# Bringing the first left piece of chunk zero in two transfers

### What does this kernel compute?

```python
def layer(x, W, Wr, A, B, bias, language):      # E = 8 experts, rank R = 16, D = 512
    logits = x @ Wr.T                           # the first layer adds 5.0 at the language's expert
    gates = softmax over the two largest logits, zero elsewhere
    h = einsum('td,erd->ter', x, A)
    return x @ W.T + bias + 2.0 * einsum('ter,eor,te->to', h, B, gates)

out = x + layer2(layer1(x))                     # layer1 has no bias
```

### What does the change do?

The left piece of chunk 0 with 256 columns (`s0`, columns 0 to 255) is brought in two transfers of 128 columns, and ScalarE casts each by itself. The high-by-high products of block 0 wait for the first cast, those of block 1 for the second. The low part of the 256 columns is still one operation on VectorE, which now waits for both casts. The other 256 columns of the chunk are the third transfer on the sync queue, with the third cast.

```diff
--- before.py
+++ after.py
@@ -171,7 +171,7 @@
 
 
         wm_in = [sem(f"wm_in{k}") for k in range(KC)]
-        s0_in = [sem("s0_a_in"), sem("s0_b_in")]
+        s0_in = [sem("s0_a_in"), sem("s0_b_in"), sem("s0_c_in")]
         m0_in = [sem("m0_a_in"), sem("m0_b_in")]
         late_in = sem("late_in")
         ar_in, b2_in, bias_in, ids_in = sem("ar_in"), sem("b2_in"), sem("bias_in"), sem("ids_in")
@@ -207,11 +207,15 @@
         stored = sem("stored")
 
         S0_CUT = 2 * P
-        s0_cols = ((0, S0_CUT), (S0_CUT, S_EARLY))
+        s0_cols = ((0, P), (P, S0_CUT), (S0_CUT, S_EARLY))
+        s0_lows = ((0, S0_CUT), (S0_CUT, S_EARLY))
         m0_cols = tuple((S_EARLY + lo, S_EARLY + hi) for lo, hi in FOLD_HALVES)
 
         def pieces_to(k):
             return k + 2
+
+        def s_highs_to(k):
+            return k + 3
 
         X_ORDER = (0, 2, 1, 3)
         A11 = 2
@@ -429,12 +433,12 @@
                 dve.wait_ge(m0_in[h], 16)
                 m_split(0, a, b, h + 1)
                 if h == 0:
-                    s_low(0, *s0_cols[0], 1)
-            s_low(0, *s0_cols[1], 2)
+                    s_low(0, *s0_lows[0], 2)
+            s_low(0, *s0_lows[1], 3)
             for k in range(1, KC):
                 dve.wait_ge(wm_in[k], 16)
                 m_split(k, S_EARLY, S_EARLY + M_COLS, pieces_to(k))
-                s_low(k, 0, S_EARLY, pieces_to(k))
+                s_low(k, 0, S_EARLY, s_highs_to(k))
             dve.wait_ge(late_hi_done, 1)
             nc.vector.tensor_tensor(late_lo[:, :, :], late_f[:, :, :], late_hi[:, :, :].bitcast(F32),
                                     ALU.subtract).then_inc(late_lo_done, 1)
@@ -725,8 +729,8 @@
 
             here, later = range(S0_CUT // P), range(S0_CUT // P, KC)
             pe.wait_ge(m_hi_done, 1)
-            pe.wait_ge(s_hi_done, 1)
             for b in here:
+                pe.wait_ge(s_hi_done, b + 1)
                 folding(b, 0, False, False, True, False, (0,))
             pe.wait_ge(m_lo_done, 1)
             for b in here:
@@ -734,7 +738,7 @@
             pe.wait_ge(s_lo_done, 1)
             for b in here:
                 folding(b, 0, True, False, False, False, (0,))
-            pe.wait_ge(s_hi_done, 2)
+            pe.wait_ge(s_hi_done, 3)
             for b in later:
                 folding(b, 0, False, False, True, False, (0,))
             pe.wait_ge(m_hi_done, 2)
@@ -751,7 +755,7 @@
             for b in later:
                 folding(b, 0, True, False, False, False)
             for k in range(1, KC):
-                pe.wait_ge(s_hi_done, pieces_to(k))
+                pe.wait_ge(s_hi_done, s_highs_to(k))
                 pe.wait_ge(m_hi_done, pieces_to(k))
                 if k < KC - 1:
                     for b in range(KC):
```

### What did one profiled run look like?

How to read it: one execution, slowest core, us unless ns; L and a number is a source line. 1 busy time by engine, 2 the same in 40 slices (tenths; PEclk the granted TensorE clock), 3 DMA queues, 4 the chain that set the end, 5 groups by cost and what they waited for, 6 DMA issues and landing times.

```text
span 70.1 us, 1147 instructions
## 1 busy us (share of the span) xinstructions
PE 66.7 (95%) x414; PEld 65.3 (93%) x414; DVE 58.6 (84%) x135; ACT 29.5 (42%) x54; POOL 22.4 (32%) x21
## 2 busy tenths in 40 slices
PE   5999999999999999999999999999999999999950
PEld 5999999999999999999999999999999999788940
DVE  1069999996799999999999996998999987789760
ACT  0633466309990839989995400083300102300000
POOL 4000000799999993000000000000000005999700
PEclk9999999999999999999999999999999999999999
DMA  0799999976000000000000000000000000009974
GB/s 0 188 386 421 415 422 389 431 264 252 4 0 0 0 0 0 0 9 0 5 0 0 0 0 0 0 0 0 0 0 9 0 0 0 5 0 376 372 275 174
DMA packets 3989, 7.71 MB, mean 110 GB/s; under 512 B 528, under 2 KB 1808, under 8 KB 3984
## 3 DMA queue, kind: packets, MB, share of 16 engines
q1 hardware_dynamic: 3696, 7.31, 27.1%
q10 hardware_dynamic: 288, 0.33, 1.5%
HBM read 5.54 MB, written 2.10 MB: 109 GB/s over the span
## 4 chain that ended last, share of the span: by engine, by line
PE 95%; DVE 1%; issue 0%
PE ps L782 43%; PE ps L718 26%; PE ps L811 18%; PE ps L695 4%; PE ps L806 2%; PE ps L698 1%; DVE x_f L689 1%
## 5 line engine op out<-in xcount | busy, mean ns | idle before, releaser
L284 POOL TENSOR_TENSOR b_lo<-b_f,b_hi 128x512 fp32r<-128x512 f32 x1 | 1.3, 1286 | 31.7 <-DVE turn_f L575 31.7
L782 PE MATMUL ps<-t_hi,wm_hi 128*128 128x392 f32 x24 | 8.3, 345 | 0.0
L782 PE MATMUL ps<-t_lo,wm_hi 128*128 128x392 f32 x24 | 8.2, 341 | 0.0
L782 PE MATMUL ps<-t_hi,wm_lo 128*128 128x392 f32 x24 | 8.2, 341 | 0.0
L718 PE MATMUL ps<-wm_hi 128*128 128x256 f32 (+1 forms) x32 | 6.5, 327 | 0.0
L718 PE MATMUL ps<-wm_lo,wm_hi 128*128 128x256 f32 (+1 forms) x32 | 6.3, 320 | 0.0
L274 POOL TENSOR_TENSOR wm_f<-x_f 128x512 f32<-128x512 f32 x2 | 2.6, 1308 | 11.1 <-DMA x_f<-xt 11.1
L718 PE MATMUL ps<-wm_hi,wm_lo 128*128 128x256 f32 (+1 forms) x32 | 6.1, 312 | 0.0
L676 DVE TENSOR_TENSOR x_f<-ps,x_f 128x512 f32<-128x512 f32 x7 | 4.7, 690 | 1.2 <-PE ps L811 1.1
L718 PEld LDWEIGHTS ps<-wm_hi,wm_lo 128*128 128x128 f32 x32 | 5.5, 196 | 0.0
L782 PE MATMUL ps<-r_hi,x_hi 128*128 128x392 f32 x16 | 5.5, 341 | 0.0
(11 more groups left out here) (112 smaller groups left out, 184.9 us busy)
## 6 DMA issues: line engine op xcount, KB each, us to landing
x_f<-xt SPq DMA_DIRECT2D x4, 512.0 KB, 9.3
out<-x_f SPq DMA_DIRECT2D x7, 256.0 KB, 2.1
wm_f<-wm SPq DMA_DIRECT2D x3, 580.0 KB, 5.8
c_f<-ar SPq DMA_DIRECT2D x1, 272.0 KB, 8.6
wm_f<-s SPq DMA_DIRECT2D x2, 128.0 KB, 3.3
turn_f<-s_late SPq DMA_DIRECT2D x1, 256.0 KB, 6.9
bias_all<-bias SPq DMA_DIRECT2D x1, 256.0 KB, 10.4
b_f<-b SPq DMA_DIRECT2D x1, 256.0 KB, 10.0
```

The costliest lines, as they stand in the source:

```text
L284: nc.gpsimd.tensor_tensor(b2_lo[:, :], b2_f[:, :], b2_hi[:, :].bitcast(F32), ALU.subtract).then_inc(b2_lo_done, 1)
L782: mm = nc.tensor.matmul(ps[:, bank, 0:SIDE], left(low_x, t, c), right(low_r, c), start=(clears and c == 0 and n == 0), stop=(c == 1 and n ...
```

### How fast was the old version?

| what | before |
|---|---|
| median of 3 runs | 71.74 us (71.71 to 72.13) |
| the profiled execution's own time | 71.94 us |
| its span | 70.1 us |
| TensorE matmul busy | 66.7 us (95%) |
| VectorE busy | 58.6 us (84%) |
| ScalarE busy | 29.5 us (42%) |
| share of TensorE in the chain that ended last | 95% |

### Faster or slower?

The kernel now needs 0.79% more time.

Over 13 runs each the kernel before took 72.03 us in the median and the changed one 72.64 us. The ratio is 1.0079, with a 95% interval of 1.0050 to 1.0108; on 72.03 us that is 0.57 us slower (0.36 to 0.78). Some executions (2 of 13 of the changed kernel, none of 13 of the kernel before, 3 of 13 and 7 of 12 of the last two experiments) keep TensorE's products at half rate for some microseconds longer and end 1.5 us or more later; the ratios leave them out, but the profiled executions of the last two experiments are such ones, and their starts alone are read here.

The account below looks back on a forecast made before the run. The prediction took the start of TensorE's unbroken stretch, 5.49 us, as the bound. To 71.74 us it added 0.2 us for the later landing and about nothing for the earlier cast: 71.94 us, range 71.70 to 72.30 us.

Parts of the forecast that it names:

- The call of within 1%: Whole kernel: the changed time stays within 1% of the time before, chance 0.93.
- TensorE sets the end, and what counts is when its unbroken stretch begins: TensorE: busy without a gap after 5.49 us, with 95% of the last chain; only that start matters.
- The earlier first cast gains nothing on the path: Start of chunk 0: first product also needs VectorE's right cast, ending 4.01 us; gain about nothing.
- One more issue costs 0.43 us at the queue: Sync queue: the third issue moves the rest of the left chunk and everything behind it 0.43 us later.
- About half of that slip, 0.2 us, reaches the landing: Last left piece of chunk 0: of the 0.43 us slip, 0.2 us reaches landing, cast and TensorE's start.
- Room at the landing before: ScalarE's second left cast: it had waited 1.08 us for its transfer, and TensorE's 5.49 us start followed it.
- Half-size packets as the way to a bad end, 72.60 us: Last left piece: full 0.43 us slip, as long again behind half-size packets; over 1% slower had chance 0.05.
- Chunk 1 has room: Chunk 1: left cast ends 7.16 us, TensorE first takes it at 8.44 us; a 0.43 us slip costs nothing.

Follow-up runs that it names:

- the last two experiments: Kernel before with an unused 8 KB transfer issued between its two left pieces, ratio 1.0073; the change with its last left piece issued second, ratio 1.0050.

### Why was the prediction wrong?

The prediction said 71.94 us, 0.2 us slower, within 71.70 to 72.30; it was 72.64 us, 0.57 us slower than before in the same comparison. The call of within 1% held, by little. The size and the range missed. (0.29 us of the distance in absolute time is that the kernel before has 72.03 us over 13 runs and had 71.74 over three. Even with that added the range would have ended at 72.59 us.)

The main cause of the measured time: the last left piece of chunk 0 became the third transfer on the sync queue, landed 0.62 us later (cast at 5.66 instead of 5.04 us), and TensorE's unbroken stretch began 0.63 us later. An unused transfer of 8 KB put in front of that piece, with nothing else changed, cost as much: ratio 1.0073 (1.0039 to 1.0107) against 1.0079 for the change. The 0.62 us are of one execution each; that the start is what moves the time is also seen in five profiled executions of five kernels, whose stretch began between 5.41 and 6.38 us: the time less that start is 66.43 to 66.48 us in all of them.

- *TensorE sets the end, and what counts is when its unbroken stretch begins.* Right. It began at 6.12 instead of 5.49 us, the folding behind it took 17.34 instead of 17.33 us, and the last piece of the chain came 0.64 us later.
- *The earlier first cast gains nothing on the path.* Right. The cast came 0.40 us earlier and the first product 0.07 us earlier; what held the first product back was the last of the identity products (started at 4.00 us), since VectorE's cast came earlier as well (3.34 instead of 3.72 us). With the two casts kept and one transfer for both, the kernel took 1.0013 of before (0.9976 to 1.0051).
- *One more issue costs 0.43 us at the queue.* Nearly right: the issues behind the left pieces began at 2.12 instead of 1.65 us, 0.47 us later, as there is a little idle time between two issues.
- *About half of that slip, 0.2 us, reaches the landing, because the transfer engines are full and a later issue means fewer foreign bytes ahead.* This is the step that failed: in the profiled executions the term was 0.63 us, the whole slip and more, and over all runs 0.57 us. For most of the piece the slip did not even reach the landing: fifteen of its sixteen shares, one to a transfer engine, were in by 4.66 us, against 4.76 us before. But a transfer is complete only with its last share, and that one came at 5.64 us, against 5.01 us before: seven of its packets started only at 4.97 to 5.22 us, by the times behind a single packet of 1.22 us, where most take 0.05 us. With the unused transfer in front it was again one share (4.60 us for the fifteenth, 5.63 us for the last). In all five kernels whose piece stood third, 6 to 83 of 128 packets started after 4.5 us; in the three where it stood second, none or one. Nor is it seen that fewer foreign packets went ahead: at 4.56 us, when the piece's last packet started in the kernel before, 54 packets of chunks 1 to 3 had started in the changed kernel, 24 with the unused transfer and 28 before. With the three transfers of the change but one cast, the profiled execution had a slip of 0.27 us, near the forecast, so the term is not the same in every execution.
- *Room at the landing before.* The prediction took the 1.08 us wait of ScalarE as the sign that the landing bound the start, and that was right only just: with one transfer and two casts a landing 0.47 us earlier gave 0.08 us, because TensorE was still busy. Where TensorE's early products ran at the higher rate, in the kernel with one transfer in packets of half the size, a landing 0.36 us earlier gave 0.35 us. As the kernel before ran in its profiled execution, the case was one-sided, with almost nothing to win and all to lose, and the range should have reached further up.
- *Half-size packets as the way to a bad end, 72.60 us.* Not needed: the unused transfer gave the whole loss with the left pieces in their packets of 1 KB. That 72.60 us lies near the measured 72.64 us is luck; it stood for a loss of 0.86 us on a lower base, and the loss was 0.57 us. With small packets alone the piece was early in the profiled execution (cast at 4.68 us), and their effect on the time is not settled: 1.0033, interval 0.9984 to 1.0083.
- *Chunk 1 has room.* Right for the change: it was cast 1.23 us later, more than the 0.43 us allowed, and TensorE did not wait for it, as it came to chunk 1 later itself (9.07 instead of 8.44 us).

What stays open is why a share comes so late in third place, and whether it is the place or the 0.47 us later issue that brings it about: no run here delayed the issue without a transfer in front, and one trace for each kernel cannot tell how often a share is held up in second place.

### What carries over to other kernels?

Before a leading transfer is split, look at what is issued behind it on the same queue, and at whether the first consumer could start any earlier at all. Here the piece that came sooner had nobody waiting for it, while the one behind it was due to about a tenth of a microsecond. For an extra issue ahead of a transfer that binds, let the range reach to its full price and more, even where the transfer engines look full (here 0.47 us at the queue and 0.57 us in the time): an average rate tells when most bytes move, and the landing is set by the last of the sixteen shares.

### What did the runs show of the hardware?

- The landing of the same transfer varies between executions by half a microsecond (cast at 5.04 and 4.57 us with the same two left transfers), and that of chunk 1 behind it by one (6.54 and 7.60 us).
- The packets of transfers on one queue overlap in time: in the changed kernel 97 of the 384 packets of chunks 1 to 3 had started before the last packet of the piece issued ahead of them. The Trainium skill, in "DMA: Bandwidth & Descriptors", section "Queues, rings and completion order", has completion as not first-in first-out for an issuing engine. Here the packets overlap, but no transfer of the left pieces or of chunk 1 completed ahead of one issued before it on that queue: chunk 1's first increment landed at 5.70 us, the piece's last one at 5.64 us.
- One share of sixteen can hold a transfer: the last landed 0.98 us behind the fifteenth in the changed kernel, 0.25 us in the kernel before. By the times a single packet of 1 KB did it, which took 1.22 us where most take 0.05 us.
- A cast that waited for the last left piece started 0.38 to 0.48 us after the piece's last packet had started, in all eight traces.
- TensorE's products over 256 columns started 0.213 us apart early on (the 1.2 GHz level) and about 0.117 us apart later (the 2.4 GHz level), while the windows of the profile gave a granted clock of 1.00 throughout. TensorE had been busy with the small matmuls since 0.77 us. When the rate rose differed between executions: in the kernel before between 5.3 and 5.5 us, in the one with the small packets already during the identity products near 3.5 us. In the profiled execution with the unused transfer it stayed at the lower level behind a wait of 0.28 us, up to about 9.9 us, and the six products from 6.11 us took 2.10 us, against 1.22 us in the changed kernel behind a wait of 0.48 us:

```profile
6.11 2.10 PE L722 MATMUL ps<-wm_hi 128*128 128x256 f32 x6 [0.28 <-ACT wm_hi L307]
```
